# Values and row sums of two attention groups as one stretch in every second step

### What is the reference?

```python
scores = jnp.einsum('bhsd,bhtd->bhst', q, k)
scores = (scores + alibi[None]) / math.sqrt(D_HEAD)
scores = 30.0 * jnp.tanh(scores / 30.0)
scores = jnp.where(causal[None, None], scores, -jnp.inf)
probs = jax.nn.softmax(scores, axis=-1)
ctx = jnp.einsum('bhst,bhtd->bhsd', probs, v)
ctx = ctx.transpose(0, 2, 1, 3).reshape(N, S, N_HEADS * D_HEAD)
return ctx @ Wo + bo
```

### What does the change do?

In the loop's batches, the values and sums of groups g and g + 1 (g = 0, 2, 4, 6) run together in step g + 3: values of g, values of g + 1, sums of g, sums of g + 1. They stand behind that step's filler and ahead of its scores. The sums of even groups take the first half of their PSUM bank and those of odd groups the second, so the second group's sums don't wait for the first's to be read. VectorE normalises both groups in that step, and its wait for the first covers the second's sums too. Batches one and eight keep their order.

```diff
+        PAIR_AT = {g + 3: g for g in range(0, NG, 2)}
...
                 mm.then_inc(pv_filled, 1)
+
+            def sums(b, g, first=False, second=False):
                 pe.wait_ge(keys_added, NG * b + g + 1)
-                if g or not first:
+                if not second and (g or not first):
                     pe.wait_ge(rsum_turned, NG * b + g)
                 for j in range(REP):
-                    mm = pe.matmul(bank[j * SQ:(j + 1) * SQ, SUM_BANK, 0:P], sum_ones[:], sc_first[:, g % 3, j, 0:P], start=True, stop=True)
+                    mm = pe.matmul(sum_half(g, j)[:, 0:P], sum_ones[:], sc_first[:, g % 3, j, 0:P], start=True, stop=True)
                 for j in range(REP):
-                    mm = pe.matmul(bank[j * SQ:(j + 1) * SQ, SUM_BANK, P:S], sum_ones[:], key_sum[:, g % 2, j, :], start=True, stop=True)
+                    mm = pe.matmul(sum_half(g, j)[:, P:S], sum_ones[:], key_sum[:, g % 2, j, :], start=True, stop=True)
                 mm.then_inc(sums_filled, 1)
+
+            def sum_half(g, j):
+                return bank[j * SQ:(j + 1) * SQ, SUM_BANK, g % 2 * S:(g % 2 + 1) * S]
+
+            def values_of_pair(b, g):
+
+                values(b, g)
+                values(b, g + 1)
+                sums(b, g)
+                sums(b, g + 1, second=True)
...
                     filler(b, step)
+                    if step in PAIR_AT:
+                        values_of_pair(b, PAIR_AT[step])
                     if step < NG:
                         scores(b, step)
-                    if step >= 2:
-                        values(b, step - 2, False)
...
-                dve.wait_ge(sums_filled, n)
-                dve.transpose(rsumT, bank[:, SUM_BANK, 0:S]).then_inc(rsum_turned, 1)
+                dve.wait_ge(sums_filled, n + 1 - g % 2 if paired else n)
+                dve.transpose(rsumT, bank[:, SUM_BANK, g % 2 * S:(g % 2 + 1) * S]).then_inc(rsum_turned, 1)
...
-                    if step >= 2:
-                        normalise(b, step - 2, False)
+                    if step in PAIR_AT:
+                        normalise(b, PAIR_AT[step], False, True)
+                        normalise(b, PAIR_AT[step] + 1, False, True)
```

More of the change, by code:

```diff
@@ L743, in weigh, with values @@
                 return mm
-            def values(b, g, first):
+            def values(b, g, first=False):
                 pe.wait_ge(masked, NG * b + g + 1)
@@ L823, in last_batch @@
                     if step >= 2:
-                        values(b, step - 2, False)
+                        values(b, step - 2)
+                        sums(b, step - 2)
                     for n in X2_BEHIND_VALUES.get(step - 2, ()):
@@ L880, in first_batch @@
                     values(0, step - 2, True)
+                    sums(0, step - 2, True)
                     if step == NG + 1:
@@ L1383, in rotate, with normalise @@
                 dve.tensor_tensor(slot[:, 1, 1], src[:, 0], sin_s[:], ALU.mult).then_inc(unit_turned, 1)
-            def normalise(b, g, first):
+            def normalise(b, g, first, paired=False):
                 n = NG * b + g + 1
```

### What did one profiled run look like?

The page is one execution under the profiler, slowest core; times in us unless marked ns, Lnnn a source line. Parts: engine busy times, 40 slices in busy tenths (PEclk is TensorE's granted clock), DMA queues, the critical chain, the costliest instruction groups (busy, mean ns, idle before and its releaser), DMA issues. The chain is left out here.

```text
span 1195.1 us, 24999 instructions
## 1 busy us (share of the span) xinstructions
PE 1160.2 (97%) x9842; PEld 807.9 (68%) x9842; DVE 864.2 (72%) x1286; ACT 532.0 (45%) x598; POOL 683.2 (57%) x557
## 2 busy tenths in 40 slices
PE   4879999999999999999999999999999999999998
PEld 3646556656667576566665677777886786786684
DVE  6877977778878777788787688889654653654654
ACT  6766664664655646546556400000342432432341
POOL 0565494784956947749569599998332322322231
PEclk9989999999999999999999999999999999999999
DMA  9454343554335425443356267771001001001000
GB/s 323 145 170 149 120 125 97 171 163 119 118 127 171 145 89 161 162 128 109 110 172 215 94 132 152 142 146 45 1 1 36 10 28 36 18 18 36 19 19 36
DMA packets 140799, 127.20 MB, mean 106 GB/s; under 512 B 44284, under 2 KB 102018, under 8 KB 140738
## 3 DMA queue, kind: packets, MB, share of 16 engines
q1 hardware_dynamic: 115784, 120.14, 33.8%
q10 hardware_dynamic: 24960, 6.29, 3.4%
HBM read 81.76 MB, written 35.21 MB: 98 GB/s over the span
## 5 line engine op out<-in xcount | busy, mean ns | idle before, releaser
L664 PE MATMUL bank<-hT_hi,w_hi 128*128 128x256 f16 x640 | 175.3, 274 | 4.8 <-DVE hT_lo L1367 4.8
L1911 POOL TENSOR_TENSOR parts<-parts 128x512 f32<-128x512 f32 x80 | 120.1, 1505 | 96.9 <-DVE parts L1383 96.9
L666 PE MATMUL bank<-hT_hi,w_lo 128*128 128x256 f16 x640 | 175.0, 273 | 0.0
L665 PE MATMUL bank<-hT_lo,w_hi 128*128 128x256 f16 x640 | 175.0, 273 | 0.0
L913 PE MATMUL bank<-kv,toep 128*128 128x288 f32 (+2 forms) x660 | 159.1, 404 | 0.5 <-ACT qT L1162 0.5
L913 PEld LDWEIGHTS bank<-kv,toep 128*128 128x128 f32 x660 | 124.7, 192 | 34.2 <-ACT qT L1162 0.8
L1916 POOL TENSOR_SCALAR_AFFINE_SELECT region_c<-region_c 128x512 f32<-128x512 f32 x128 | 111.4, 894 | 54.0 <-ACT region_c L1129 54.0
L1929 POOL TENSOR_TENSOR ctx_lo<-ctx,ctx_hi 128x512 f16<-128x512 f32 x64 | 98.7, 1543 | 73.7 <-ACT ctx_hi L1105 73.7
L2059 POOL TENSOR_TENSOR sqsum<-sqsum,toep 128x512 f32<-128x512 f32 x56 | 71.2, 1271 | 110.0 <-ACT toep L1291 109.9
L1126 ACT ACTIVATE region_c<-bank,cap_scale 128x1536 f32<-128x1536 f32 x64 | 98.7, 1543 | 69.7 <-PE bank L730 69.1
L1304 ACT ACTIVATE silu<-bank 128x512 f32<-128x512 f32 x64 | 38.2, 597 | 178.2 <-PE bank L992 174.8
(11 more groups left out here) (180 smaller groups left out, 2659.9 us busy)
## 6 DMA issues: line engine op xcount, KB each, us to landing
unit_halves<-halves SPq DMA_DIRECT2D x80, 256.0 KB, 2.2
q_both<-unit_halves SPq DMA_DIRECT2D x64, 256.0 KB, 2.9
q_high<-unit_halves SPq DMA_DIRECT2D x64, 128.0 KB, 3.0
toep<-kernel_padded SPq DMA_DIRECT2D x32, 256.0 KB, 4.1
wffn<-w_gu SPq DMA_DIRECT2D x6, 1280.0 KB, 6.4
cpair<-ctx_pairs SPq DMA_DIRECT2D x32, 176.0 KB, 4.7
xin<-x SPq DMA_DIRECT2D x8, 512.0 KB, 3.9
region_o<-wq SPq DMA_DIRECT2D x4, 1024.0 KB, 11.1
```

What stands on the lines that cost most here:

```text
L664: pe.matmul(dst, lh, rh, start=first and k == 0, stop=False)
L665: pe.matmul(dst, lh, rl, start=False, stop=False)
L666: mm = pe.matmul(dst, ll, rh, start=False, stop=last and k == n - 1)
L1911: pool.tensor_tensor(slot[:, 0], slot[:, 0], slot[:, 1], ALU.add).then_inc(unit_summed, 1)
```

### How long did it take before?

| | |
|---|---|
| time, median of 3 runs | 1198.01 us (1195.68 to 1201.23) |
| profiled execution: its own time, its span | 1196.81 us, 1195.1 us |
| TensorE matmul busy | 1160.2 us (97%) |
| VectorE, ScalarE, GpSimd busy | 864.2, 532.0, 683.2 us |
| mean granted clock of TensorE | 0.994 of full speed |

### What was predicted before the run?

The prediction took TensorE to set the time in the loop's batches; 7.6 us of waits less 0.85 us saved, about 6.6 us in each of six batches, gave 40 us and 1238 us. It forecast 1236 us, range 1221 to 1251 us.

### What happened to the run time?

Slower: a run takes 4.7% more time than it did.

The changed kernel takes 1253.55 us (median of 4 runs, 1250.73 to 1254.88) where the kernel before takes 1198.17 us: the ratio is 1.047, with a 95% interval of 1.0451 to 1.0489. It is slower, on the side that was forecast, but by 55 us where 38 were forecast, and the time lies 2.6 us above the range.

What follows compares the result with a forecast made beforehand.

Steps and rivals of the forecast that it cites:

- The saving: In the loop's batches, four visits fewer to the 32-column tiles, each about 0.21 us, in six batches: 5 us.
- The three waits: TensorE waiting for low halves at the outputs that open steps 5, 7 and 9: about 2.0, 3.5 and 2.3 us.
- its 7.4 us: Step 7: group 2's low half comes 7.4 us after tanh of group 5 begins, as in the kernel before.
- nearer 6 us: Steps 5 and 9: the time the low halves of groups 0 and 4 need, put at nearer 6 us.
- the sum: Loop's batches: 7.6 us of waits less 0.85 us saved, about 6.6 us a batch, times six is 40 us.
- costs in full: Loop's batches: TensorE's timeline has no gap worth naming, so every new wait of TensorE adds its full length.
- The strongest way to the other side: Loop's batches: earlier normalisation and quieter VectorE bring low halves before their outputs; no wait, only 5 us saved: 1193 us.

### Why was the prediction right in its cause and too low in its sum?

**The main cause of the measured outcome.** In the loop's batches, of ten steps each, TensorE waits, at the outputs that open steps 5, 7 and 9, for the low half (what the rounding to f16 leaves) of the context of groups 0, 2 and 4. ScalarE and GpSimd take the low half of group g behind tanh, exp and mask of group g + 3, whose scores TensorE does two steps ahead of that output. In step 7 it came 7.24 us after that tanh began, and 7.36 us before the change. Before the change 7.65 us of TensorE work lay in between; the change moved two groups' values out of there and left 3.7. With the low halves alone taken one place earlier on those two engines, and the change otherwise as it is, the kernel took 1215.9 us instead of 1253.6.

**The saving** was put at four visits to the 32-column tiles (stretches of values and sums) fewer in a batch, 0.85 us a batch or 5 us in all. It came: a pair of groups takes 3.70 us where two visits took 3.94, 0.96 us a batch. Entering and leaving the tiled shape costs about 0.1 us each. The Trainium skill (TensorEngine Tiling (Array Packing), Key Properties) says that a change of tiling mode drains TensorE; the traces agree, with a pitch of 0.31 us on entering and 0.33 to 0.34 us on leaving instead of 0.22.

**The three waits** were put at 2.0, 3.5 and 2.3 us. The trace after has idle times of 1.81, 3.43 and, in step 9, 1.57 us, with 0.40 us just ahead of it for the next batch's standardised input. Idle time counts from the modelled end of a matmul, 0.38 us behind its start, while the next could have started after 0.22; so each wait costs 0.16 us more than it shows, and the three are 1.97, 3.59 and 2.29 us (the last of two waits). They were sized rightly. That the waits would fall in the odd steps and that steps 6 and 8 would have none was right.

A part of this was luck. Step 7's wait is the longest, since GpSimd's two mask instructions took 2.89 us there, while a bf16 instruction of VectorE ran for 2.02 us; most other pairs of them in the batch took 1.22, and in steps 5 and 9 the low half came 5.58 us after tanh and not 7.24. The prediction took its 7.4 us over from the kernel before, where the masks were short but the low half itself took 2.94 us, so another instruction was stretched by about as much. In the batch where that VectorE instruction began 0.87 us ahead of the masks instead of 0.21, they took 2.22 us and the wait was 2.77: both times the masks ended 1.1 us after that instruction did. The Trainium skill (SBUF — State Buffer, "SBUF: two separate sides") says that VectorE and GpSimd share one port pair as an exclusive lock; these rows fit that, but no run here moved the VectorE instruction away to show it. In step 5 two small errors cancelled: the low half was put at "nearer 6 us" and took 5.58, and 3.74 us of TensorE work lay in between where 3.9 had been assumed.

**The step that failed** is the sum, "7.6 us of waits less 0.85 us saved, about 6.6 us a batch, times six is 40 us", with its premise that every new wait of TensorE "costs in full". It costs more than in full: behind the 3.4 us wait of step 7 the granted clock fell from 2.4 to 1.2 GHz, and the matmuls that followed started 0.43 us apart instead of 0.22. With that wait filled by 15 matmuls whose results nobody reads, the clock stayed up in step 7, and a batch took 86.74 us instead of 88.41, a fall being worth 1.67 us. The sum by measured terms: a batch without a fall is 86.74 - 79.32 = 7.42 us longer than before, 44.5 us in six; the six batches of the changed kernel, 532.4 us, are 12.0 us more than six of 86.74. Together that is the 56.5 us by which the loop grew. The 12.0 us hold eight falls, six behind step 7's wait and two behind shorter ones; where step 5's wait had one, the waits behind it were shorter. So the clock's 12.0 us were missing altogether, and the rest, 6.6 us a batch, was 0.8 us short of the measured 7.42: the terms 2.0, 3.5 and 2.3 less 0.85 are 6.95 and had been added up 0.35 us too low, and a wait of 0.27 us of idle time, 0.43 in all, for a rotation on VectorE in step 5 wasn't counted. The forecast of 1236 us was also 2 us below its own sum of 1238.

The Trainium skill (TensorE: Matmul & The Clock Gate, "What's actually happening") says that TensorE's clock has two states, 1.2 GHz when idle and 2.4 GHz when busy. The trace agrees: the two pitches, 0.43 and 0.22 us, are those two levels. The loop's batches of the kernel before couldn't show a fall, as TensorE never idled in them. Its batch one did, behind a wait for a transfer:

```profile
77.27 0.61 PE L729 MATMUL bank<-q_both,k_high 128*128 128x512 f16 x1 [6.57 <-DMA q_high<-unit_halves]
77.66 0.63 PE L730 MATMUL bank<-q_high,k_low 70*128 70x512 f16 x1
78.09 0.63 PE L729 MATMUL bank<-q_both,k_high 128*128 128x512 f16 x1
```

The granted clock was 0.50 from 79 to 82 us there, while behind an idle time of 3.34 us at 40.34 it was 1.00. So that trace had the sign that a wait can cost more than its length, but not that one of 3.4 us would.

**The strongest way to the other side**, that earlier normalisation lets the low halves come before their outputs, fell: normalisation wasn't what the low halves waited for in the changed kernel, where ScalarE's rounding of groups 0, 2 and 4 waited for it 0.19 us at most. It came into play in other orders. With the low halves taken earlier, ScalarE's rounding of group 0 waited 1.30 to 1.62 us for it, and waits of TensorE of 1.2 and 1.1 us a batch for work of VectorE that stands behind two normalisations remained. With one group's values in each step, still ahead of the scores (1215.8 us), the rounding of group 2 waited 1.19 us. Whether moving that work of VectorE as well would bring the kernel below the time of before wasn't tried.

### What carries over to other kernels?

When work moves on an engine that sets the time, ask what else it was doing there: these values filled the time that another engine's chain needed. So measure the distance from the start of such a chain to its consumer, in us of TensorE work, and compare it with the chain's length, before and after; here 7.65 against 7.36, with 0.3 us to spare, foretold the loss. And price a wait of TensorE of several microseconds by its length and by the slower matmuls that may follow it, here 1.67 us a fall of the clock.

### What did the runs show of the hardware that wasn't expected?

- A fall of the granted clock cost 1.67 us, and came behind the 3.4 us wait in each of five batches, and behind one of 2.8 us in the sixth.
- Shorter waits had one only at times: in the changed kernel the 1.8 us wait in step 5 in one batch of six and the 1.6 us wait in step 9 in another; with step 7's wait filled, the 1.6 us wait in step 9 in two batches of six. The two kernels with no wait above 1.6 us in the loop, the one with the low halves taken earlier and the one with one group's values in each step, kept a clock of 1.00 in all six batches.
- Filling a wait with matmuls whose results nobody reads made the kernel about 8 us faster.
